# Image transformer: five score banks and two general banks instead of four and three

## The chip, the cores and the metric

The kernel runs on one core of a Trainium2 chip. The metric is the device time of one execution in microseconds (us), the median of several runs. The core has a matrix engine (TensorE, PE in the profile), a vector engine (VectorE, DVE), a scalar engine (ScalarE, ACT), GpSimd (POOL), and SyncE (SP), which here only issues transfers. Matmul results land in PSUM, which this kernel divides into 8 banks of 128 partitions x 512 fp32 values.

## The reference

An image transformer (4 layers) works on 32 images of 197 tokens of width 128; its output, joined with 77 text tokens per image, then goes through an attention, a mixture of experts, a dilated attention and a second mixture of experts. The change concerns the image transformer alone:

```
for i in range(DEPTH):                       # 4
    y = layernorm(h, ln1_w[i], ln1_b[i])
    q, k, v = split(y @ qkv_w[i] + qkv_b[i]) # 8 heads of 16
    attn = softmax(einsum('bhnd,bhmd->bhnm', q, k) * scale, axis=-1)
    o = einsum('bhnm,bhmd->bhnd', attn, v)
    h = h + (o @ proj_w[i] + proj_b[i])
    y = layernorm(h, ln2_w[i], ln2_b[i])
    y = gelu(y @ fc1_w[i] + fc1_b[i])
    h = h + (y @ fc2_w[i] + fc2_b[i])
```

## The kernel before

`build` runs the phases one after the other, each with its own block of five engine programs. The image transformer is the call of `attention_phase` with the tag "vit": T=197 tokens per image in nt=2 tiles, groups of G=4 images (g = 0 to 3), 8 rounds per layer and 4 layers, so N=32 rounds (index k). Since nt*T = 394 <= 512, this call has `wide` true. The second call, tag "att" (274 tokens), has `wide` false.

The order of the work is written out as a list of events on a clock of ticks (`order_of`). All engines walk the same list, each doing its part of an event. A round begins every PER = 36 ticks, and the work of four rounds overlaps: in round k stand the query, key and value projections of k, the first score pass of k-1 (its last part) and k, the second score pass of k-1, and the MLP of k-2 and k-3. Events that write a PSUM bank:

- Score banks `SB`, one per score job: "s" (PE L357, scores of one head in both tiles, read by DVE's row maximum L614) and "st" (PE L370, transposed scores minus the maximum, read by ACT's exponential L495 into `vit_PR`). Each image has 8 of either. From tick 4 to tick 13 and from tick 18 to tick 35 of a round the two kinds alternate, one of each per tick; ticks 0 to 3 have "s" only, ticks 14 to 17 "st" only.
- General banks `GB`, ten uses per image: "yT" and "y2T" (transposes L330, read by ACT L449), "qk" (L338, read by ACT L481), "v" (L345, read by DVE L604), "m" (maxima transposed, L379, read by DVE L632), "o" (L406, read by DVE L641 and L642), "oT" (L417, ACT L511), "proj" (L423, DVE L660), "fc1" (L430, two GELUs of ACT L518, with a table load before the first and one after the last, L525) and "fc2" (L438, added to H by DVE L668).
- "pv" (L395) multiplies the exponentials by the values into bank 4, read by ACT L503.

Both rings are handed out in the order of the list: the n-th general use gets bank n % NGB (`use`), the n-th score job bank n % 4 (`suse`). Before PE fills a bank again it waits on `gfree` or `sfree` until the reader of the former content is done, so a general use waits for the reader three general uses back, and a score job for the reader four score jobs back. PE takes its events strictly in order: while it waits for a bank, everything behind it in the list waits too, score jobs included. DVE and ACT also go in order.

Off PE the maxima ("m") go by way of DVE's copy to `vit_MT` and 3 transfers (SP L313) into QS; queries and keys are split by POOL and spread by 12 transfers per image (SP L307, event "stack") into QS and KS. PE's first "s" of an image waits for these 12, its first "st" for the 3.

Of the kernel before, what the change touches and what calls it, by code (L numbers as in the profile page):

```python
# [70 lines left out]
def attention_phase(nc, tag, H, tokens, group, layers, w, ident, identb, mask_in):  # L71
# [7 lines left out]
    wide = nt * T <= 512  # L79
# [58 lines left out]

    order = order_of()
    two = 1 if wide else 2  # L140
    NGB = 3 if wide else 2
    needs = {"yT": 1, "qk": two, "v": 1, "m": 1, "o": two, "oT": 1, "proj": 1, "y2T": 1, "fc1": 1, "fc2": 1}
    use, uses = {}, 0
    for ev, k, g, _ in order:
        for i in range(needs.get(ev, 0)):
            use[ev, k, g, i] = (uses % NGB, uses // NGB)
            uses += 1
    scores = [x for x in order if x[0] in ("s", "st")]
    suse = {(ev, k, j): (u % 4, u // 4) for u, (ev, k, g, j) in enumerate(scores)}

    with ExitStack() as ctx:
        sems = Semaphores(nc, ctx)
# [4 lines left out]
        def signal(name):  # L157
            return sems.take(f"{tag}_{name}")
# [44 lines left out]
        nm = sb("nm", [P, 2 * G * nt])  # L203
        tmp = sb("tmp", [P, 2 * G * nt])
        banks = [ctx.enter_context(nc.psum_tensor(f"{tag}_ps{i}", [P, 512], F32)) for i in range(8)]
        SB, GB = banks[0:4], banks[8 - NGB:8]
        OB = [banks[4][:, 0:T], banks[4][:, 2 * P:2 * P + T]] if wide else [banks[4][:, 0:T], banks[5][:, 0:T]]

        scr = nc.dram_tensor(f"{tag}_scr", (G, P, 2, 3, T), BF16).ap()

        gready = [signal(f"gready{i}") for i in range(NGB)]
        gfree = [signal(f"gfree{i}") for i in range(NGB)]
        z_ready = signal("z_ready")
# [8 lines left out]
        spilled = [signal(f"spilled{g}") for g in range(G)]  # L222
        stacked = [signal(f"stacked{g}") for g in range(G)]
        m_stacked = [signal(f"m_stacked{g}") for g in range(G)]
        sready = [signal(f"sready{i}") for i in range(4)]
        sfree = [signal(f"sfree{i}") for i in range(4)]
        mp_ready = signal("mp_ready")
        mT_ready = signal("mT_ready")
        pv_done = signal("pv_done")
# [1944 lines left out]
def build(nc, d, out):  # L2174
# [3 lines left out]
    with ExitStack() as ctx:  # L2178
# [13 lines left out]
        with nc.sbuf_tensor("H", [P, BATCH, 2, P], F32) as H:  # L2192
            embed_phase(nc, H, hA, dict(conv=d["conv_w"], base=d["emb_base"], pos=d["pos"], W=d["txt_W"],
                                        idx=d["idx"], table=d["table"], vocab=d["table"].shape[0],
                                        x=d["x"]), ident)
            attention_phase(nc, "vit", H, IMAGE, 4, 4,
                            dict(qkv=d["vit_qkv"], proj=d["vit_proj"], cols=d["vit_cols"], rows=d["vit_rows"],
                                 bvm=d["vit_bvm"], fc1=d["vit_fc1"], fc2=d["vit_fc2"]), ident, identb, d["mask_image"])
            final_norm_phase(nc, H, hA, d["norm_wb"])
        with nc.sbuf_tensor("H3", [P, BATCH, 3, P], F32) as H:  # L2200
            move_phase(nc, "in0", H, Geometry(TOKENS), hA, False)
            attention_phase(nc, "att", H, TOKENS, 2, 1,
                            dict(qkv=d["att_qkv"], proj=d["att_proj"], cols=d["att_cols"], rows=d["att_rows"],
                                 bvm=d["att_bvm"]),
                            ident, identb, d["mask_all"])
            move_phase(nc, "out0", H, Geometry(TOKENS), hB, True)
# [135 lines left out]
```

## Time and profile before

| what | value |
|---|---|
| median of 3 runs | 5298.21 us (5289.97 to 5306.24) |
| the profiled execution | 5297.24 us, of which its span is 5295.4 us |
| image transformer | about 184 to 1855 us of the span: 1671 us |
| one round in its steady part | 52.31 us (818.59 to 870.90), PE busy 43.09, DVE 36.49, ACT 35.81 |

The profile is of one execution. A timeline row gives the start of a group of instructions (us from the span's start), how long it took, the engine, the source line, the operation with its output and inputs, their count, and in brackets the idle time of the engine before it with what ended it. A round is recognised by the first "fc1" (L430) of the round; the one looked at closely begins at 818.59. In this text "fc1 g1" means the event fc1 for image 1 of its group.

### The profile page before, as it was taken

The page shows a single profiled execution, that of the slowest core. Times are in us where ns is not written, and L with a number is a line of the kernel's source. Part 1 is how long each engine was busy: PE and PEld are TensorE (multiplying, and loading weights), DVE is VectorE, ACT ScalarE, POOL GpSimd, SP SyncE. Part 2 cuts the span into 40 slices and gives each one's busy share as a digit, 9 for nine tenths or more (in the row PEclk, how much of TensorE's full clock was granted, in tenths as well). Part 3 has the DMA queues.
Part 4 walks back from the last instruction along what each step waited for, and adds up shares of the span by engine and source line. Part 5 has one row for each costly group of instructions (what it writes and reads, how often), then busy time and mean ns, then how long its engine had stood idle before and what let it go on. Part 6 is the DMA issues. An engine that isn't in the chain of part 4 may idle for free. (4 is left out here: it accounts for less than half of the span.)

```text
span 5295.4 us, 99252 instructions
## 1 busy us (share of the span) xinstructions
PE 4012.9 (76%) x31045; PEld 2929.0 (55%) x31045; DVE 3493.1 (66%) x11084; ACT 2130.0 (40%) x5155; POOL 2355.0 (44%) x2960
## 2 busy tenths in 40 slices
PE   9578887888888813888856698869999999983560
PEld 9456665666666611444434598536666666653550
DVE  3676666667676654777737543768888888875332
ACT  1376767666767711555634455311111111100220
POOL 2233333333333311222205655726666666656547
PEclk9799999999999955888977899979999999995785
DMA  6332333233323203222234222220000000012332
GB/s 202 74 77 69 72 74 74 70 72 76 74 68 74 58 23 92 60 62 65 61 81 145 64 70 64 77 81 4 5 4 5 4 5 4 5 37 76 101 108 76
DMA packets 506462, 333.05 MB, mean 63 GB/s; under 512 B 263041, under 2 KB 465233, under 8 KB 503393
## 3 DMA queue, kind: packets, MB, share of 16 engines
q1 hardware_dynamic: 483489, 284.71, 20.8%
q0 software_dynamic: 20224, 41.00, 2.7%
q8 instruction: 258, 4.23, 0.3%
q14 instruction: 251, 2.06, 0.1%
q10 hardware_dynamic: 2240, 1.05, 0.1%
HBM read 208.37 MB, written 116.52 MB: 61 GB/s over the span
## 5 line engine op out<-in xcount | busy, mean ns | idle before, releaser
L1741 PE MATMUL dil_ps<-dil_AT,dil_spread 128*128 128x274 f32 (+9 forms) x2496 | 703.6, 393 | 47.0 <-DVE dil_AV L1904 43.7
L614 DVE TENSOR_REDUCE vit_Mx<-vit_ps 128x2 f32<-128x394 f32 x1024 | 564.8, 565 | 262.9 <-PE vit_ps L357 224.7
L1803 POOL TENSOR_TENSOR dil_AV<-dil_AV 128x548 f32<-128x548 f32 (+8 forms) x288 | 402.5, 1398 | 459.8 <-DVE dil_AV L1904 455.3
L538 POOL CAST vit_parts<-vit_qk 128x197 bf16<-128x197 f32 x256 | 82.0, 351 | 1159.3 <-ACTq L487 1120.6
L495 ACT ACTIVATE vit_PR<-vit_ps 128x394 f32<-128x394 f32 x1024 | 480.1, 497 | 284.4 <-PE vit_ps L370 246.2
L1741 PEld LDWEIGHTS dil_ps<-dil_AT,dil_spread 128*128 128x128 f32 x2496 | 425.0, 190 | 251.1 <-issue 133.6
L1904 DVE TENSOR_TENSOR dil_AV<-dil_ps,dil_vpad 128x274 f32<-128x274 f32 (+9 forms) x1248 | 473.7, 409 | 116.2 <-PE dil_ps L1741 102.5
L357 PE MATMUL vit_ps<-vit_KS,vit_QS 96*128 96x197 bf16 x2048 | 361.8, 261 | 130.9 <-DMA vit_KS<-vit_scr 80.5
L1872 DVE TENSOR_TENSOR dil_PR<-dil_q,dil_kpad 128x1096 f32<-128x1096 f32 (+5 forms) x416 | 458.4, 1121 | 3.5 <-ACT dil_kpad L1770 3.1
L370 PE MATMUL vit_ps<-vit_QS,vit_KS 99*128 99x197 bf16 x2048 | 346.6, 257 | 100.0 <-ACT vit_PR L495 80.3
L614 DVE TENSOR_REDUCE att_Mx<-att_ps 128x1 f32<-128x274 f32 x768 | 316.7, 439 | 150.1 <-PE att_ps L357 130.0
L940 POOL DMA_INDIRECT moe_zs<-moe_Z,moe_slot x276 | 265.3, 961 | 246.1 <-DVE moe_slot L1302 162.9
L495 ACT ACTIVATE att_PR<-att_ps 128x274 f32<-128x274 f32 x768 | 278.8, 399 | 181.3 <-PE att_ps L370 160.8
L1809 POOL TENSOR_TENSOR dil_AV<-dil_AV 128x274 f32<-128x274 f32 (+4 forms) x320 | 323.1, 1010 | 25.1
L968 POOL DMA_INDIRECT moe_Z<-moe_ys,moe_slot x276 | 262.9, 952 | 103.1 <-issue 82.3
L370 PEld LDWEIGHTS vit_ps<-vit_QS,vit_KS 99*128 99x128 bf16 x2048 | 165.9, 101 | 245.3 <-ACT vit_PR L495 130.8
L357 PE MATMUL att_ps<-att_KS,att_QS 96*128 96x274 bf16 x768 | 232.5, 310 | 68.3 <-DVE att_Mx L614 42.0
L357 PEld LDWEIGHTS vit_ps<-vit_KS,vit_QS 96*128 96x128 bf16 x2048 | 172.4, 101 | 201.9 <-DMA vit_KS<-vit_scr 94.3
L370 PE MATMUL att_ps<-att_QS,att_KS 99*128 99x274 bf16 x768 | 227.7, 307 | 51.6 <-ACT att_PR L495 42.2
L538 POOL CAST att_parts<-att_qk 128x274 bf16<-128x274 f32 x64 | 24.6, 414 | 527.0 <-ACTq L487 527.0
L456 ACT ACTIVATE vit_Z<-H,vit_nm,vit_rs 128x128 f32<-128x128 f32 x512 | 222.9, 486 | 85.8 <-DVE vit_nm L596 81.7
L395 PE MATMUL vit_ps<-vit_PR,vit_VA 128*32 128x197 f32 x4096 | 244.9, 360 | 1.4 <-ACT vit_PR L495 1.2
(324 smaller groups left out, 9283.4 us busy)
## 6 DMA issues: line engine op xcount, KB each, us to landing
vit_scr<-vit_parts SPq DMA_DIRECT2D x128, 295.5 KB, 2.5
vit_QS<-vit_scr SPq DMA_DIRECT2D x768, 49.2 KB, 2.3
vit_KS<-vit_scr SPq DMA_DIRECT2D x768, 49.2 KB, 2.4
emb_XI<-in_x SPq DMA_DIRECT2D x16, 1182.0 KB, 8.4
att_scr<-att_parts SPq DMA_DIRECT2D x32, 411.0 KB, 2.8
att_QS<-att_scr SPq DMA_DIRECT2D x192, 68.5 KB, 2.7
att_KS<-att_scr SPq DMA_DIRECT2D x192, 68.5 KB, 3.0
moe_xs<-moe_zs SPq DMA_DIRECT2D x152, 64.0 KB, 1.8
```

Of the source, the lines that this page charges most:

```text
L357: mm = e.matmul(SB[b][:, i * T:(i + 1) * T], QS[0:96, q, g, h, geo.start[t]:geo.start[t] + P], KS[0:96, q, g, h, :], start=True, stop=True)
L370: mm = e.matmul(SB[b][:, i * T:(i + 1) * T], KS[0:99, q, g, h, geo.start[t]:geo.start[t] + P], QS[0:99, q, g, h, :], start=True, stop=True)
L395: mm = e.matmul(OB[h // 4][SLOT * (h % 4):SLOT * (h % 4 + 1), :], VA[:, q, g, t, h, :], PR[:, (k * J + i) % SLOTS, at:at + T], start=(t == ...
L495: e.activation(PR[:, i % SLOTS, :], SB[b][:, 0:JW], ACT.Exp, scale=HD ** -0.5)\
L614: e.tensor_reduce(Mx[:, g, ts[0]:ts[-1] + 1, h], SB[b][:, 0:JW].rearrange("p (t k) -> p t k", k=T), AX.X, ALU.max).then_inc(sfree[b], 1)
L940: e.indirect_dma_start(zs, bass.IndirectOffsetOnAxis(ap=slot[0:n, t, k:k + 1], axis=0), Z[0:n, s % ZR, t - s * SG, :], None).then_inc(scat ...
L968: e.indirect_dma_start(YG[0:n, g % YGR, i // 2, k, :], None, ys, bass.IndirectOffsetOnAxis(ap=slot[0:n, t, k:k + 1], axis=0))\
L1741: e.matmul(BB[j % BBS][:, c:T], spread[:, FOUR * gr + slot, :], AT[:, g % 2, s, c:T], start=True, stop=True).then_inc(b_ready, 1)
L1803: e.tensor_tensor(pairs[:, :, 0, c:T], pairs[:, :, 0, c:T], pairs[:, :, 1, c:T], ALU.add)\
L1809: e.tensor_tensor(av[:, 0, c:T], av[:, 0, c:T], av[:, 2, c:T], ALU.add).then_inc(quad_ready, 1)
L1872: ins = e.tensor_tensor(buf[:, x:x + n, c:T], qg[:, c:T].unsqueeze(1).to_broadcast([P, n, T - c]), windows(kpad, g % RING, o, n, step, c), ...
L1904: e.tensor_tensor(AV[:, quad % AVS, i % FOUR, c:T], BB[j % BBS][:, c:T], vpad[:, g % RING, at + c:at + T], ALU.mult).then_inc(av_ready, 1)
```

## The change

For a wide phase (the image transformer) the general ring shrinks from three banks (5, 6, 7) to two (6, 7), and bank 5 joins the score ring, which grows from four (0 to 3) to five (0 to 3 and 5). The 14 semaphores of the rings stay 14. For the other attention the numbers stay at four score and two general banks. The other phases are untouched.

```diff
     order = order_of()
     two = 1 if wide else 2
-    NGB = 3 if wide else 2
+    NGB, NSB = 2, 5 if wide else 4
...
     scores = [x for x in order if x[0] in ("s", "st")]
-    suse = {(ev, k, j): (u % 4, u // 4) for u, (ev, k, g, j) in enumerate(scores)}
+    suse = {(ev, k, j): (u % NSB, u // NSB) for u, (ev, k, g, j) in enumerate(scores)}
...
-        SB, GB = banks[0:4], banks[8 - NGB:8]
+        SB, GB = banks[0:4] + banks[5:5 + NSB - 4], banks[6:8]
...
-        sready = [signal(f"sready{i}") for i in range(4)]
-        sfree = [signal(f"sfree{i}") for i in range(4)]
+        sready = [signal(f"sready{i}") for i in range(NSB)]
+        sfree = [signal(f"sfree{i}") for i in range(NSB)]
```

No instruction is added, removed or moved on any engine; only the banks, and with them the waits, differ. On PE, at the start of a round (ticks 0 to 3, where the four fc1 stand), the banks before (`vit_ps5` is bank 5) were:

```order
L430 MATMUL vit_ps5<-vit_y2T,vit_W1 128x197 x2
L417 MATMUL vit_ps6<-ident,vit_ON 128x128 x2
L357 MATMUL vit_ps2<-vit_KS,vit_QS 128x197 x2
L330 MATMUL vit_ps7<-ident,vit_Z 128x128 x2
L430 MATMUL vit_ps5<-vit_y2T,vit_W1 128x197 x2
L379 MATMUL vit_ps6<-identb,vit_Mp 24x128 x2
L357 MATMUL vit_ps3<-vit_KS,vit_QS 128x197 x2
L430 MATMUL vit_ps7<-vit_y2T,vit_W1 128x197 x2
```

and in the changed kernel, at the same place:

```order
L430 MATMUL vit_ps6<-vit_y2T,vit_W1 128x197 x2
L417 MATMUL vit_ps7<-ident,vit_ON 128x128 x2
L357 MATMUL vit_ps5<-vit_KS,vit_QS 128x197 x2
L330 MATMUL vit_ps6<-ident,vit_Z 128x128 x2
L430 MATMUL vit_ps7<-vit_y2T,vit_W1 128x197 x2
L379 MATMUL vit_ps6<-identb,vit_Mp 24x128 x2
L357 MATMUL vit_ps0<-vit_KS,vit_QS 128x197 x2
L430 MATMUL vit_ps7<-vit_y2T,vit_W1 128x197 x2
```

The rows stand in the same order. Before, the second fc1 took the bank of the first; now it is the transpose ahead of it (yT, L330) that takes it, and the third fc1 takes the bank of the second. Further on in the same round (ticks 5 to 9), PE before:

```order
L357 MATMUL vit_ps3<-vit_KS,vit_QS 128x197 x2
L438 MATMUL vit_ps5<-vit_W2,vit_hid 128x128 x4
L370 MATMUL vit_ps0<-vit_QS,vit_KS 128x197 x2
L357 MATMUL vit_ps1<-vit_KS,vit_QS 128x197 x2
L417 MATMUL vit_ps6<-ident,vit_ON 128x128 x2
L370 MATMUL vit_ps2<-vit_QS,vit_KS 128x197 x2
L357 MATMUL vit_ps3<-vit_KS,vit_QS 128x197 x2
L330 MATMUL vit_ps7<-ident,vit_Z 128x128 x2
L438 MATMUL vit_ps5<-vit_W2,vit_hid 128x128 x4
```

and changed:

```order
L357 MATMUL vit_ps3<-vit_KS,vit_QS 128x197 x2
L438 MATMUL vit_ps6<-vit_W2,vit_hid 128x128 x4
L370 MATMUL vit_ps5<-vit_QS,vit_KS 128x197 x2
L357 MATMUL vit_ps0<-vit_KS,vit_QS 128x197 x2
L417 MATMUL vit_ps7<-ident,vit_ON 128x128 x2
L370 MATMUL vit_ps1<-vit_QS,vit_KS 128x197 x2
L357 MATMUL vit_ps2<-vit_KS,vit_QS 128x197 x2
L330 MATMUL vit_ps6<-ident,vit_Z 128x128 x2
L438 MATMUL vit_ps7<-vit_W2,vit_hid 128x128 x4
```

The order is again the same. Now the transpose yT (L330) takes the bank of the fc2 in the second row, where before the next fc2 did; the score jobs go round five banks instead of four.

## Rows read from the trace of the kernel before

**Rows 1.** The page, part 1: busy us, share of the span, instructions of each engine.

```profile
PE 4012.9 (76%) x31045; PEld 2929.0 (55%) x31045; DVE 3493.1 (66%) x11084; ACT 2130.0 (40%) x5155; POOL 2355.0 (44%) x2960
```

**Rows 2.** Windows: stretch, its length, busy us by engine, PEclk, DMA share, GB/s.

```profile
184.00:1855.00 1671.00, 1359.49 (x12672) 1017.77 (x12672) 1157.75 (x3912) 1128.36 (x2611) 581.97 (x1132) 0.93 0.31 72
818.59:870.90 52.31, 43.09 (x402) 31.90 (x401) 36.49 (x124) 35.81 (x85) 18.50 (x36) 0.93 0.31 73
822.80:826.20 3.40, 3.40 (x25) 2.01 (x24) 0.89 (x3) 1.61 (x5) 0.00 (x0) 0.51 0.56 109
851.00:859.80 8.80, 7.00 (x76) 4.51 (x75) 6.25 (x17) 8.07 (x21) 5.30 (x10) 1.00 0.36 73
```

**Rows 3.** Waits of PE, 184 to 1880 us: us in total, times, longest us.

```profile
PE vit_ps L357 <- DMA vit_KS<-vit_scr: 80.5, 54, 11.2
PE vit_ps L370 <- ACT vit_PR L495: 80.3, 155, 1.0
PE vit_ps L430 <- ACT vit_hid L518: 55.5, 30, 1.9
PE vit_ps L357 <- DVE vit_Mx L614: 48.2, 62, 1.4
```

**Rows 4.** Timeline of PE at the start of the round: start, us, what.

```profile
819.67 0.38 PE L330 MATMUL vit_ps<-ident,vit_Z 128*128 128x128 f32 x2
821.94 0.91 PE L430 MATMUL vit_ps<-vit_y2T,vit_W 128*128 128x197 f32 x4 [1.89 <-ACT vit_hid L518]
...
823.39 1.57 PE L430 MATMUL vit_ps<-vit_y2T,vit_W 128*128 128x197 f32 x4
...
827.88 0.61 PE L423 MATMUL vit_ps<-vit_Wp,vit_OT 128*128 128x128 f32 x4
...
828.50 0.63 PE L345 MATMUL vit_ps<-vit_Wv,vit_yT 128*128 128x128 f32 x4
```

**Rows 5.** Timeline of ACT, the start of the round and one row further on.

```profile
821.06 0.74 ACT L518 ACTIVATE vit_hid<-vit_ps,vit_colsA 128x197 f32<-128x197 f32 x2
821.91 0.38 ACT L511 ACTIVATE vit_OT<-vit_ps 128x256 f32<-128x256 f32 x1
...
823.06 0.74 ACT L518 ACTIVATE vit_hid<-vit_ps,vit_colsA 128x197 f32<-128x197 f32 x2
...
827.48 0.74 ACT L481 ACTIVATE vit_qk<-vit_ps,vit_colsA 128x197 f32<-128x197 f32 x2 [0.49 <-PE vit_ps L338]
828.34 0.74 ACT L518 ACTIVATE vit_hid<-vit_ps,vit_colsA 128x197 f32<-128x197 f32 x2
...
851.02 0.73 ACT L481 ACTIVATE vit_qk<-vit_ps,vit_colsA 128x197 f32<-128x197 f32 x2
```

**Rows 6.** Timeline of DVE: proj and fc2 added to H, and o read.

```profile
828.62 0.42 DVE L660 TENSOR_TENSOR H<-vit_ps,H 128x256 f32<-128x256 f32 x1 [0.66 <-PE vit_ps L423]
...
835.94 0.42 DVE L668 TENSOR_TENSOR H<-vit_ps,H 128x256 f32<-128x256 f32 x1
...
850.03 0.42 DVE L642 TENSOR_TENSOR vit_ON<-vit_ps,vit_RD 128x256 f32<-128x256 f32 x1
```

**Rows 7.** Timeline of PE further on in the round.

```profile
833.97 0.34 PE L357 MATMUL vit_ps<-vit_KS,vit_QS 96*128 96x197 bf16 x2 [1.06 <-DVE vit_Mx L614]
...
835.29 0.34 PE L357 MATMUL vit_ps<-vit_KS,vit_QS 96*128 96x197 bf16 x2 [0.58 <-DVE vit_Mx L614]
...
836.51 2.05 PE L438 MATMUL vit_ps<-vit_W,vit_hid 128*128 128x128 f32 x8 [0.66 <-DVE H L668]
...
849.54 0.86 PE L338 MATMUL vit_ps<-vit_yT,vit_Wqk 128*128 128x197 f32 x4
...
856.80 0.34 PE L370 MATMUL vit_ps<-vit_QS,vit_KS 99*128 99x197 bf16 x2 [0.95 <-ACT vit_PR L495]
...
860.59 0.34 PE L357 MATMUL vit_ps<-vit_KS,vit_QS 96*128 96x197 bf16 x2 [0.66 <-DMA vit_KS<-vit_scr]
```

**Rows 8.** Timeline of SP: the last six of an image's 12 transfers.

```profile
855.91 2.80 SPq L307 DMA_DIRECT2D vit_KS<-vit_scr  x6
```

## The prediction

> **What bounds the kernel now.** I read the page's busy shares first: PE is the busiest engine over the whole program, at 76% [rows 1]. The change touches the image transformer alone, so I read its windows next. There PE works 1359 of 1671 us, with DVE at 1158 and ACT at 1128, and one steady round of 52.31 us holds 43.09 us of PE work, so about 9.2 us of PE idleness [rows 2]. No engine is full. The round is set by PE's fixed order together with the waits inside it. The waits of PE say which they are: 80.3 us end with ACT's exponential and 48.2 us with DVE's row maximum, both of them the readers of score banks; 55.5 us end with the GELU, reader of a general bank, in 30 places, that is once a round; 80.5 us end with the spread transfers of queries and keys [rows 3]. So the score ring stands for 128.5 us of waiting, which is what a fifth bank can reach, and the general ring for far less at three banks. The question is what it costs at two.
>
> For that I go through one round, the one that begins at 818.59, and ask at each general use: when had the reader two uses back finished, against when PE started here? Where that reader ended later than PE's start, the change adds a wait. A reader's end to PE's start costs 0.14 us after ACT or DVE in the rows where PE was kept waiting by it (GELU ends 821.06 + 0.74 = 821.80, PE starts 821.94) [rows 4, 5]; I use that throughout. All delays below are of the changed round against the same round before, both begun at 818.59.
>
> **The GELU place, ticks 0 to 3.** Before, fc1 g1 waited for the first GELU, which has the table load ahead of it. Now the transpose yT ahead of it has that bank, so PE stops at 819.67 instead and goes on at 821.94, late by 2.27 us [rows 4, 5]. The 1.89 us at fc1 g1 go in return. But fc1 g1 now comes behind the transpose and needs the bank of oT, which ACT leaves at 821.91 + 0.38 = 822.29; with a handshake it starts near 822.45, late by 0.5. Its GELU ran from 823.06 to 823.80, and shifts by 0.5 to end at 824.30. That bank is now the one of fc1 g2, which starts at 824.44 instead of 823.39: **late by 1.05** [rows 4, 5]. From here PE is the late one (ACT waited 0.49 us for qk, for one), so all follows by 1.05. Then proj, at 827.88, needs the bank that qk leaves at 827.48 + 0.74 = 828.22, shifted to 829.27; with the handshake 829.41, **late by 1.53**. And v, at 828.50, needs the bank of the last GELU, 829.08 + 1.05 + 0.14 = 830.27, **late by 1.77** [rows 4, 5].
>
> **The DVE place, ticks 5 to 9.** DVE starts a long unbroken piece of work with proj's addition at 828.62; that start is late by 1.53, and so is what follows on DVE [rows 6]. Before, PE stopped three times for DVE here: 1.06, 0.58 and 0.66 us, in sum 2.30 [rows 7]. With five banks the first two stops, at score jobs, go. The third does not: yT stands ahead of fc2 g2 and now needs the bank of fc2 g1, whose addition ends at 835.94 + 0.42 = 836.36, shifted to 837.89. yT starts at 838.03, and fc2 g2 one transpose (0.2 us) later at 838.25 instead of 836.51: **late by 1.74** [rows 6, 7]. The fifth score bank has let PE run ahead only to stop at a general bank. This is the point of the argument: PE's lead is set by the shortest ring that it meets.
>
> **The place after the statistics, ticks 18 to 28.** proj of the next image waits for qk's reader as above, by my reading 0.2 us, so PE and DVE are late by 1.96. DVE reads o, behind its chain of small operations, until 850.03 + 0.42 = 850.45 [rows 6]. qk, which PE started at 849.54, now needs that bank: 850.45 + 1.96 + 0.06 is 852.47, late by 2.93 [rows 7]. ACT reads qk 0.1 us after PE's 0.86 us, at 853.43 instead of 851.02: late by 2.41. From there ACT is full, 8.07 of 8.80 us [rows 2, 5]. PE's stops on the exponential there (0.95 us the longest [rows 7]) shrink, since PE is now late itself, but PE comes out behind ACT, one score job (0.18 us) further ahead of it than before: **late by 2.23**. That 0.18 us is all that the fifth bank earns where the reader is the bound. Two more general uses (y2T and oT) cost up to 0.6 us each, but stand ahead of stops of 0.66 us for transfers [rows 7] and of the exponential, which absorb them. The transfers themselves start behind DVE's copy of the maxima, and are late by DVE's 1.96: SP issues the last six from 855.91 to 858.71, and PE starts on them at 860.59 [rows 7, 8]. So they cap nothing and save nothing beyond this.
>
> **The sum.** The round ends late by about 2.2 us. No later general use of it has its reader two back ending after PE's start, so this carries into the next. With the 30 rounds that show the GELU stop [rows 3] it is 30 x 2.2 = 66 us on the profiled execution's own 5297.24, or 5363; that execution lies 1 us from the median of the runs, so I change nothing for it, and round to 5360. Bounds for a round: at the least 0.5 us, where only the shift of fc1 g1 stays and stops behind it absorb the rest; at the most the waits add up with nothing absorbed, 1.77 + 0.2 + 0.98 + 0.6 = 3.6 us, with 0.98 what qk adds. That is 15 to 108 us, 5312 to 5405. I take the value from the walk, since each of its links is a pair of rows.
>
> **A rule of the skill beside this.** At the score banks PE waits 128.5 us for their readers at a depth of four [rows 3]. The Trainium skill, Perfetto Trace Analysis, section Matmuls, has independent matmul groups rotate through different PSUM banks, so that evacuation by ACT or DVE overlaps the next group's matmuls. Read for the score jobs it is for the change (5235 by the first rival below), read for the general ones it is against it; by the rows above, the general ones weigh more.
>
> **The rivals.** First, **the fifth score bank pays and the kernel is faster.** All 128.5 us of score stops [rows 3] go and the general waits cost the walk's 66: 5297 - 128.5 + 66 = 5235. For it: the 30 or so places with a stop near 1 us. It decides the case only if the readers have slack right behind each stop; ACT's 8.07 of 8.80 us and DVE's unbroken piece speak against that [rows 2, 6]. In part it would give 5260 to 5280. Chance 0.08.
>
> Second, **no change**: the transfers' stops of 80.5 us, 2.7 a round [rows 3], and the score stops take up nearly all of the new waits, which leaves under 0.5 us a round, 5297 + 30 x 0.3 = 5306. It needs the transfers not to be late with DVE, while they stand behind its copy. Chance 0.11.
>
> Third, **PE's clock falls more often.** After the 1.89 us stop at fc1 g1, PE's granted clock was 0.51 of full speed, its 1.2 GHz level, from 822.80 to 826.20, with PE busy all the time; over the phase it was 0.93 [rows 2, 4]. More idleness gathered in one place can bring one more such stretch a round; PE does in 3.4 us what takes 1.7 at 2.4 GHz, so up to 1.7 us a round on top of 2.2: 5297 + 30 x 3.9 = 5414. Chance 0.14. The Trainium skill, TensorE: Matmul & The Clock Gate, section "A second HAM failure mode: psum-queue depth-cycling", tells of such a kernel, in which cycling through PSUM banks left PE idle briefly and often enough for the clock to go to and fro.
>
> That the change doesn't do what it says can't well be: the banks of every row are fixed when the program is built.
>
> **How the numbers follow.** Chances: the walk, 5315 to 5400, 0.65; faster 0.08; no change 0.11; the clock, 5400 to 5440, 0.14; the rest, above 5440, 0.02. The range from 5303 to 5425 takes in the walk with its bounds, about half of the no-change case and two thirds of the clock's. A measurement of this kernel can tell about 0.3%, or 16 us, from no change. Faster by more than that: 0.08, within it 0.12, slower 0.80.
>
> **What would show it.** In the changed kernel the stop of fc1 (L430) on the GELU should be gone, and in its place, 30 times, a stop of about 2.1 us at L330 on ACT's GELU, with a second one, near 0.7 us, at L430. L330 should also wait for DVE's addition L668, and L338 for DVE's L642. Waits of L357 for L614 should nearly vanish, and those of L370 for L495 shrink to under half. A steady round should take 54 to 55 us. The phases after the image transformer should take the same time. The prediction is wrong if the steady round is at or under 52.3 us, if the L330 stops are there but the L614 and L495 stops give more back than they cost, or if the clock over the phase leaves 0.93.

## The result, and the profile after

The changed kernel takes 5383.6 us (median of 4 runs, 5382.18 to 5384.66) against 5300.68 us before in the same comparison: a ratio of 1.0159, 95% interval 1.0141 to 1.0176. That is 83 us slower; 5360 was forecast. The profiled execution took 5382.18 us, 85 us more than the one before.

All of it lies in the image transformer. Windows of the kernel before, ahead of that phase, in it and behind it, then the same three of the changed kernel (stretch, length, busy us by engine, PEclk, DMA share, GB/s):

```profile
0.00:165.00 165.00, 124.74 (x1152) 124.50 (x1152) 63.41 (x172) 27.02 (x67) 31.08 (x36) 0.92 0.59 172
165.00:1880.00 1715.00, 1381.62 (x12800) 1036.95 (x12800) 1174.13 (x3974) 1148.38 (x2656) 592.72 (x1152) 0.93 0.30 71
1880.00:5295.00 3415.00, 2506.57 (x17093) 1767.54 (x17093) 2255.61 (x6940) 954.55 (x2434) 1731.18 (x1772) 0.85 0.19 54
```

```profile
0.00:165.00 165.00, 124.27 (x1152) 124.03 (x1152) 63.51 (x172) 27.42 (x68) 31.16 (x36) 0.93 0.59 172
165.00:1965.00 1800.00, 1438.88 (x12800) 1065.37 (x12800) 1173.67 (x3972) 1151.27 (x2655) 594.15 (x1152) 0.91 0.29 68
1965.00:5380.00 3415.00, 2503.65 (x17093) 1764.16 (x17093) 2258.01 (x6940) 956.30 (x2434) 1737.18 (x1772) 0.85 0.19 54
```

The phase is 85 us longer with the same instructions, and the 3415 us behind it are unchanged. The surprise stands in PE's column: of the 85 us, PE was **busy** for 57 us more (1438.88 against 1381.62) and idle for only 28 us more. The same 12800 matmuls took longer, at a granted clock of 0.91 instead of 0.93. The clock explains only a part of that, as the table of the clock below shows. DVE and ACT were busy as before.

The waits of PE in the changed kernel (us in total, times, longest), to be held against [rows 3]:

```profile
PE vit_ps L330 <- ACT vit_hid L518: 68.0, 29, 2.3
PE vit_ps L330 <- DVE H L668: 57.8, 29, 2.0
PE vit_ps L357 <- DMA vit_KS<-vit_scr: 44.1, 36, 4.8
PE vit_ps L357 <- ACT vit_PR L495: 33.3, 78, 1.0
PE vit_ps L330 <- ACTq L514: 23.4, 29, 0.8
PE vit_ps L379 <- ACTq L452: 16.7, 29, 0.8
PE vit_ps L338 <- DVE vit_ON L642: 15.7, 21, 1.2
...
PE vit_ps L370 <- DVE vit_Mx L614: 6.4, 28, 0.6
```

The score stops went from 128.5 us to about 40 (L357 on L495 and L370 on L614; with five banks a job of one kind waits for a reader of the other). Every stop that the walk named is there: the transpose L330 on the GELU, L330 on DVE's addition L668, L338 on DVE's L642. The transfers' stops shrank, 80.5 to 44.1 us.

The round that answers to the walk's begins at 836.26. Timeline of PE, to be held against [rows 4, 7]:

```profile
839.85 0.41 PE L330 MATMUL vit_ps<-ident,vit_Z 128*128 128x128 f32 x2 [2.34 <-ACT vit_hid L518]
840.40 0.91 PE L430 MATMUL vit_ps<-vit_y2T,vit_W 128*128 128x197 f32 x4
...
842.23 1.45 PE L430 MATMUL vit_ps<-vit_y2T,vit_W 128*128 128x197 f32 x4 [0.43 <-ACT vit_hid L518]
843.60 1.54 PE L395 MATMUL vit_ps<-vit_PR,vit_VA 128*32 128x197 f32 x16
...
847.46 0.68 PE L423 MATMUL vit_ps<-vit_Wp,vit_OT 128*128 128x128 f32 x4 [0.32 <-ACT vit_qk L481]
...
848.23 0.71 PE L345 MATMUL vit_ps<-vit_Wv,vit_yT 128*128 128x128 f32 x4
...
856.17 0.66 PE L330 MATMUL vit_ps<-ident,vit_Z 128*128 128x128 f32 x2 [2.02 <-DVE H L668]
```

Measured from the round's start, yT comes 3.59 us in (1.08 before), fc1 g2 5.97 (4.80), proj 11.20 (9.29) and v 11.97 (9.91). The walk's delays were 2.27, 1.05, 1.53 and 1.77; these are 2.51, 1.17, 1.91 and 2.06. The stop at L330 is 2.34 us where I wrote about 2.1, the second at L430 0.43 where I wrote 0.7. So against that one round before, the walk was nearly right. Over many rounds it was not: as a mean over 27 rounds (the 6th to the 32nd), fc1 g2 is late by 1.69 us, proj by 2.99 and v by 3.18. The windows of the GELU place below show why.

### The profile page after: what moved, and what is told of

Same layout as the page of the kernel before. It is cut to its first block and busy times, and to the rows that moved or that the text cites. A ratio compares the mean times of both kernels' runs of the same rounds, so it can differ in the third digit from the quotient of the medians.

```text
span 5380.3 us, 99252 instructions
## 1 busy us (share of the span) xinstructions
PE 4066.8 (76%) x31045; PEld 2953.6 (55%) x31045; DVE 3495.2 (65%) x11084; ACT 2135.0 (40%) x5155; POOL 2362.5 (44%) x2960
## 3 DMA queue, kind: packets, MB, share of 16 engines
q14 instruction: 252, 2.06, 0.1%
q10 hardware_dynamic: 2240, 1.05, 0.1%
## 5 line engine op out<-in xcount | busy, mean ns | idle before, releaser
L614 DVE TENSOR_REDUCE vit_Mx<-vit_ps 128x2 f32<-128x394 f32 x1024 | 565.4, 566 | 327.6 <-PE vit_ps L357 289.9
L495 ACT ACTIVATE vit_PR<-vit_ps 128x394 f32<-128x394 f32 x1024 | 480.2, 497 | 288.6 <-PE vit_ps L370 250.7
L357 PE MATMUL vit_ps<-vit_KS,vit_QS 96*128 96x197 bf16 x2048 | 362.6, 261 | 87.5 <-DMA vit_KS<-vit_scr 53.3
L614 DVE TENSOR_REDUCE att_Mx<-att_ps 128x1 f32<-128x274 f32 x768 | 316.9, 439 | 147.2 <-PE att_ps L357 127.2
L370 PE MATMUL vit_ps<-vit_QS,vit_KS 99*128 99x197 bf16 x2048 | 344.1, 256 | 25.3 <-DVE vit_Mx L614 6.4
L495 ACT ACTIVATE att_PR<-att_ps 128x274 f32<-128x274 f32 x768 | 279.2, 399 | 180.1 <-PE att_ps L370 159.2
L357 PE MATMUL att_ps<-att_KS,att_QS 96*128 96x274 bf16 x768 | 231.9, 310 | 69.3 <-DVE att_Mx L614 42.1
L370 PE MATMUL att_ps<-att_QS,att_KS 99*128 99x274 bf16 x768 | 226.8, 306 | 52.0 <-ACT att_PR L495 43.1
L357 PEld LDWEIGHTS vit_ps<-vit_KS,vit_QS 96*128 96x128 bf16 x2048 | 178.0, 101 | 147.0 <-DMA vit_KS<-vit_scr 64.5
L330 PE MATMUL vit_ps<-ident,vit_Z 128*128 128x128 f32 x512 | 108.6, 296 | 196.2 <-ACT vit_hid L518 68.0
L456 ACT ACTIVATE vit_Z<-H,vit_nm,vit_rs 128x128 f32<-128x128 f32 x512 | 222.8, 486 | 84.6 <-DVE vit_nm L596 80.5
L370 PEld LDWEIGHTS vit_ps<-vit_QS,vit_KS 99*128 99x128 bf16 x2048 | 172.7, 101 | 145.0 <-issue 124.0
```

The source lines that it names most:

```text
L357: mm = e.matmul(SB[b][:, i * T:(i + 1) * T], QS[0:96, q, g, h, geo.start[t]:geo.start[t] + P], KS[0:96, q, g, h, :], start=True, stop=True)
L370: mm = e.matmul(SB[b][:, i * T:(i + 1) * T], KS[0:99, q, g, h, geo.start[t]:geo.start[t] + P], QS[0:99, q, g, h, :], start=True, stop=True)
L456: a = e.activation(out[:, t, :], h[:, t, :], ACT.Identity, scale=rs[:, at + t:at + t + 1], bias=nm[:, at + t:at + t + 1])
L495: e.activation(PR[:, i % SLOTS, :], SB[b][:, 0:JW], ACT.Exp, scale=HD ** -0.5)\
L614: e.tensor_reduce(Mx[:, g, ts[0]:ts[-1] + 1, h], SB[b][:, 0:JW].rearrange("p (t k) -> p t k", k=T), AX.X, ALU.max).then_inc(sfree[b], 1)
```

## The experiments

All ratios are to the kernel before, run beside them.

**The general ring alone.** Three general banks become two, the score ring keeps four.

```diff
-    NGB = 3 if wide else 2
+    NGB, NSB = (2, 4) if wide else (2, 4)
...
-        SB, GB = banks[0:4], banks[8 - NGB:8]
+        SB, GB = (banks[0:4], banks[6:8]) if wide else (banks[0:4], banks[6:8])
```

> The general ring shrinks to two banks, the score ring stays at four; bank 5 is unused. Theory (the general waits are the cost, the fifth score bank earns 0.2 to 0.4 us a round): 5384 to 5400 us, that is 0 to 16 us above the changed kernel. Rival (the fifth bank gives back a good part of the 128 us of score stops, and the general ring costs correspondingly more than the walk says): 5420 us or more.

Measured: 5376.47 us, ratio 1.0150 (1.0128 to 1.0171), below the 5384 to 5400 of the theory and far from the rival's 5420. The changed kernel stands at 1.0159 (1.0141 to 1.0176). The fifth score bank earns nothing that can be measured. Its waits show why: the score stops are there again (100 us), but the stops at general banks are shorter by about as much, above all L330 on L668, 24.6 us against 57.8.

```profile
PE vit_ps L330 <- ACT vit_hid L518: 54.8, 29, 2.1
PE vit_ps L370 <- ACT vit_PR L495: 52.6, 113, 1.0
PE vit_ps L357 <- DVE vit_Mx L614: 47.8, 89, 1.1
...
PE vit_ps L330 <- DVE H L668: 24.6, 28, 0.9
```

**The added waits of ticks 0 to 3 alone.** The rings are those of before; the general uses named in a set also wait for the reader two uses back.

```diff
             if n > 0:
                 e.wait_ge(gfree[b], n)
+            if key in two_back and (key[0], key[2]) in {("yT", 0), ("fc1", 1), ("m", 1), ("fc1", 2), ("qk", 0), ("fc1", 3), ("proj", 2), ("v", 0)}:
+                pb, pn = use[two_back[key]]
+                e.wait_ge(gfree[pb], pn + 1)
```

> Rings as before (four and three); only the eight general uses of ticks 0 to 3 (yT g0, fc1 g1, m g1, fc1 g2, qk g0, fc1 g3, proj g2, v g0) also wait for the reader two uses back. Theory of the walk: late by 1.77 us at v, 1.5 to 1.7 us a round at the end, 30 x 1.6 = 48 us, so 5345 to 5355 us. Rival (most of the cost arises at the later places, behind qk and y2T): under 5325 us. Rival (the clock): over 5365 us, with more half-clock stretches in the profile.

Measured: 5369.15 us, ratio 1.0129 (1.0104 to 1.0154). Eight waits a round, in one place, carry 73 us of the 83, more than the walk gave them, and in the direction of the clock's rival. Yet PE's stops in that place are only 25 us more than before (the lines of this kernel are 5 higher, so L335, L435 and L428 are L330, L430 and L423): 61.6 + 11.4 + 7.2 = 80.2, against 55.5 [rows 3].

```profile
PE vit_ps L335 <- ACT vit_hid L523: 61.6, 29, 2.3
...
PE vit_ps L435 <- ACT vit_hid L523: 11.4, 33, 2.1
...
PE vit_ps L428 <- ACT vit_qk L486: 7.2, 23, 0.3
```

**All other added waits alone.** The same edit with `not in`.

> The complement: rings as before; every general use of the image transformer except the eight of ticks 0 to 3 also waits for the reader two uses back. Theory of the walk: without the GELU place these waits cost about 0.2 at proj, 0.5 to 1 at qk, the rest is absorbed: 0.5 to 0.8 us a round, 5315 to 5325 us. Rival (the later places carry the cost): 5350 us or more.

Measured: 5293.19 us, ratio 0.9996 (0.9985 to 1.0008): no change, where the walk had 5315 to 5325. The stops are there all the same, in the same size as in the kernel with four and two banks (the line numbers of this kernel are 5 higher):

```profile
PE vit_ps L435 <- ACT vit_hid L523: 49.6, 30, 1.9
PE vit_ps L375 <- ACT vit_PR L500: 48.5, 96, 1.0
...
PE vit_ps L335 <- DVE H L673: 24.5, 28, 0.9
PE vit_ps L343 <- DVE vit_ON L647: 21.7, 24, 1.2
PE vit_ps L384 <- ACTq L457: 17.1, 30, 0.8
```

Over 60 us of new stops (the last three rows) did not change the time. They stand ahead of old ones, of DVE's additions, of the transfers and of the exponential, which become shorter by as much (L370 on L495, here L375, from 80.3 to 48.5 us; the transfers from 80.5 to 51.2). A second part may be the clock. In this kernel the time at 1.2 GHz fell as well, in PE's busy time from 230 to 199 us (table below), and up to half of those 31 us, about 15 us or 0.5 us a round, can have paid for the waits. So this run does not show that the waits are free at an equal clock, and the walk's 0.5 to 0.8 us a round for them stays open here. No run filled these stops.

**Where the clock was low.** To see what the GELU place costs, I cut the trace at the first matmul of ticks 0 and 5 of six rounds in a row. Kernel before, then changed:

```profile
765.89:775.05 9.16, 7.27 (x65) 6.03 (x63) 4.71 (x16) 7.68 (x19) 0.99 (x3) 1.00 0.48 107
818.59:829.31 10.72, 8.83 (x64) 6.80 (x63) 4.70 (x16) 7.67 (x19) 0.98 (x3) 0.84 0.33 75
870.97:880.12 9.15, 7.27 (x65) 6.03 (x63) 4.70 (x16) 7.67 (x18) 0.99 (x3) 1.00 0.37 78
922.85:932.00 9.15, 7.27 (x65) 6.04 (x63) 4.71 (x16) 7.67 (x19) 0.99 (x3) 1.00 0.34 70
975.48:986.17 10.69, 8.80 (x65) 6.83 (x63) 4.71 (x16) 7.68 (x19) 0.93 (x3) 0.84 0.32 66
1028.78:1037.94 9.16, 7.28 (x65) 6.05 (x63) 4.71 (x16) 7.68 (x19) 0.99 (x3) 1.00 0.34 69
```

```profile
782.78:795.24 12.46, 9.45 (x64) 6.72 (x63) 5.33 (x18) 8.62 (x19) 1.68 (x4) 0.86 0.46 110
836.26:849.12 12.86, 9.63 (x64) 6.84 (x63) 5.34 (x18) 8.62 (x19) 1.68 (x4) 0.87 0.24 48
892.50:906.38 13.88, 11.06 (x64) 7.82 (x63) 5.34 (x18) 8.63 (x19) 1.68 (x4) 0.75 0.23 46
949.08:961.95 12.87, 9.64 (x65) 6.86 (x63) 5.35 (x18) 8.63 (x19) 1.68 (x4) 0.87 0.25 51
1005.45:1017.90 12.45, 9.49 (x65) 6.97 (x63) 5.14 (x18) 8.63 (x19) 1.64 (x4) 0.86 0.25 50
1060.10:1074.12 14.02, 11.06 (x65) 7.81 (x63) 5.33 (x18) 8.63 (x19) 1.68 (x4) 0.76 0.22 45
```

Before, the clock was full here in four rounds of six, and the place took 9.16 us. In the other two it fell to 1.2 GHz for a part, and the place took 10.7. The walk's round, 818.59, is one of these two. In the changed kernel the clock falls here in all six, and the place takes 12.5 to 14.0 us. Over 27 rounds it fell here in 10 before and in 26 changed. The next table is my own sum over the trace's clock records: the time at 1.2 GHz per round, as a mean over these 27 rounds, and in the last column, for the whole phase, how much of that time lay inside the kernel's own matmuls. The last three kernels are described further on.

| kernel | ticks 0 to 4 | ticks 9 to 13 | whole round | in PE's busy time, whole phase |
|---|---|---|---|---|
| before | 1.26 us | 4.25 | 7.08 | 230 us |
| changed | 4.42 | 1.64 | 8.85 | 293 |
| four and two | 4.42 | 2.06 | 7.71 | 251 |
| added waits, ticks 0 to 3 | 5.06 | 2.90 | 9.73 | 311 |
| added waits, all others | 0.88 | 3.00 | 5.94 | 199 |
| changed, filled | 0 | 2.61 | 5.69 | 199 |
| before, filled | 0 | 3.61 | 6.32 | 202 |
| three and four | 0 | 0 | 3.54 | 141 |

The same event at full clock, from the kernel before:

```profile
847.86 0.88 PE L395 MATMUL vit_ps<-vit_PR,vit_VA 128*32 128x197 f32 x16
```

At 1.2 GHz pv (L395) takes 1.54 us (843.60 in the changed kernel) where it takes 0.88 here, so at most half of such busy time is lost; that is an estimate from these rows. The 63 us more in the changed kernel are then worth up to 32 of the 57 us that PE was busy longer. The other 25 us or so are not the clock, and which matmuls they belong to was not traced.

**Keeping PE at work inside the stop.** Ahead of yT g0's bank wait, the changed kernel also waits for the (long free) bank of the next score job and does 19 transposes of the identity into it. They are extra work, overwritten by that job.

```diff
+                fill = {("yT", 0): 19} if wide else {}
...
+                        nev, nk, ng, nj = next(x for x in order[at:] if x[0] in ("s", "st"))
+                        b, n = suse[nev, nk, nj]
+                        if n > 0:
+                            e.wait_ge(sfree[b], n)
+                        for _ in range(fill[ev, g]):
+                            e.transpose(SB[b][:, 0:P], ident[:, :], ident[:, :])
```

> The changed kernel, with 19 transposes of the identity into a free score bank just ahead of yT g0's bank wait (once a round, about 2.0 us of PE work inside a stop of 2.34 us); the score job after it overwrites them. Theory (the extra cost over the walk is the half clock that follows the stop: 4.4 us of it in ticks 0 to 4 of a round, against 1.3 before): the granted clock stays at full in ticks 0 to 4, and 1.3 to 2.2 us a round are saved, 5384 - 40 to 66 = 5318 to 5344 us. Rival (the waits alone are the cost): 5375 to 5390 us, with the clock up and the time the same.

Measured: 5348.72 us, ratio 1.0093 (1.0077 to 1.0110). Adding 19 useless transposes a round makes the kernel 35 us faster, a little less than the 40 to 66 expected. The intervals do not meet: 1.0077 to 1.0110 filled, 1.0141 to 1.0176 unfilled.

**The same in the kernel before**, with `fill = {("fc1", 1): 16}`, inside its stop at fc1 g1:

> The kernel before, with 16 such transposes just ahead of fc1 g1's bank wait (about 1.7 us of PE work inside a stop of 1.88 us). Theory: only 1.3 us of half clock a round stand in ticks 0 to 4, so it saves at most 0.6 us a round here, 5280 to 5296 us, and the distance between the filled changed kernel and this one is 45 to 60 us, the walk's waits. Rival (the clock has no part in the change): the distance stays at 80 us or more.

Measured: 5282.55 us, ratio 0.9963 (0.9949 to 0.9976), 16 us faster, as expected. The windows of ticks 0 to 4 of the two, filled changed kernel first, two rounds of each:

```profile
832.34:843.63 11.29, 10.13 (x83) 8.07 (x82) 5.33 (x18) 8.62 (x19) 1.68 (x4) 1.00 0.28 56
886.75:898.05 11.30, 10.14 (x84) 8.08 (x82) 5.34 (x18) 8.63 (x19) 1.68 (x4) 1.00 0.29 57
```

```profile
812.83:821.98 9.15, 9.01 (x81) 7.78 (x79) 4.70 (x16) 7.67 (x19) 0.98 (x3) 1.00 0.37 92
865.63:874.79 9.16, 9.02 (x81) 7.79 (x79) 4.71 (x16) 7.68 (x19) 0.99 (x3) 1.00 0.34 69
```

With the clock full in both, the GELU place takes 11.3 us against 9.15, 2.14 us more. That is the price of the waits at this place; the walk had 1.77. The mean of the six windows above is 13.1 us changed and 9.7 before, 3.4 us more: the rest, 1.3 us, is the clock. Over the whole kernel the two filled ones lie 5348.72 - 5282.55 = 66 us apart, against 83 unfilled. So the waits are worth about 66 us, where 45 to 60 was expected, and the clock adds about 17 (by the ratios, 1.0093 - 0.9963 is 69 us and 1.0159 is 84, which leaves 15). The 66 us stand well clear of the noise, but the 17 are rough: the intervals of the three ratios together are worth about 15 us either way. The profiled executions give 26: from its first to its last matmul the phase takes 1798 against 1713 us unfilled, and 1765 against 1706 filled.

**The first wait alone**: only yT g0 also waits for the GELU of fc1 g0.

> The kernel before, with one added wait a round: yT g0 also waits for the GELU of fc1 g0 (the reader two uses back). The stop ends at the same moment as before, the transpose comes after it instead of ahead. Theory of the walk: 0.2 to 0.4 us a round, 5302 to 5310 us. Rival (the stop being a little longer and earlier brings the half clock into ticks 0 to 4 in most rounds): 1.5 us a round or more, 5340 us or more, with over 3 us of half clock in ticks 0 to 4 of a round.

Measured: 5319.00 us, ratio 1.0041 (1.0022 to 1.0060), between the two expectations. At v the round is late by 0.34 us (mean of 27 rounds), which is 10 us in 30 rounds, as the walk has it. The other half goes together with more time at 1.2 GHz, 9.10 us per round instead of 7.08, though most of that stands not in ticks 0 to 4 (1.64 us), where the rival put it, but later in the round. That the clock is its cause was not tested.

**The other seven waits of ticks 0 to 3**, without yT's:

> The kernel before, with the added waits of ticks 0 to 3 on the reader two uses back except that of yT g0: fc1 g1, m g1, fc1 g2, qk g0, fc1 g3, proj g2, v g0. With the transpose ahead of the stop as before, fc1 g2 waits for the second GELU until 823.94 instead of 823.39 in the round of the walk (+0.55), proj for qk's reader (+0.5) and v for the last GELU (+0.2). Theory: 1.2 us a round, and the waits add up to e2: 20 us for yT's alone (e8, 5319) and 35 to 50 us for these, 5330 to 5345 us. Rival (they cost only together with yT's, by a stop long enough to bring the half clock): under 5315 us.

Measured: 5363.40 us, ratio 1.0114 (1.0092 to 1.0136), above both expectations. I had left out of that sum that fc1 g1 waits for oT's reader also without yT's wait. It starts 0.58 us late, fc1 g2 1.20 us late, and v 2.67 us late, with 3.03 us at 1.2 GHz in ticks 0 to 4. Without the wait that the walk put first, these seven cost 65 us of the 73. The two parts, 20 and 65 us, add up to 85, but the three intervals are too wide to say that the waits overlap.

**The change in the other direction**: three score banks (0 to 2), four general banks (3, 5, 6, 7).

```diff
+    NGB, NSB = (4, 3) if wide else (2, 4)
...
+        SB, GB = (banks[0:3], [banks[3]] + banks[5:8]) if wide else (banks[0:4], banks[6:8])
```

> The change in the other direction: three score banks (0 to 2) and four general banks (3, 5, 6, 7). Theory: the GELU stop of fc1 g1 (55 us over the phase) goes for the most part, since it comes from fc1 g1 taking the bank of fc1 g0, but score jobs now wait for the reader three back, the other kind one and a half ticks earlier, and the stops on L495 and L614 (128 us) grow; sum 5290 to 5340 us. Rival (general banks are what the kernel lacks): 5250 us or less. Rival (three score banks throttle it): over 5360 us.

Measured: 5266.01 us, ratio 0.9937 (0.9915 to 0.9958). This version beats both kernels, 30 us under the one before, and falls between the theory (5290 to 5340) and its rival (5250 or less). Its score stops are the largest of all, 177 us in the first and third of these rows, and that costs less than the general waits did:

```profile
PE vit_ps L357 <- ACT vit_PR L495: 124.5, 192, 1.3
PE vit_ps L357 <- DMA vit_KS<-vit_scr: 70.2, 42, 9.6
PE vit_ps L370 <- DVE vit_Mx L614: 52.0, 123, 1.3
PE vit_ps L379 <- ACT vit_hid L518: 38.4, 29, 1.3
```

The GELU stop is shorter (38.4 us at L379 against 55.5 at L430), and there is no time at 1.2 GHz in ticks 0 to 13 of a round; over a whole round it is 3.54 us, half of before. The gain seems to lie there: in this phase PE is idle for 325 us against 332 before, but busy for 1358 against 1382. Of its busy time 141 us were at 1.2 GHz against 230, which by the estimate above is worth up to 44 us, more than the whole gain. So this division of the banks stops PE hardly less; by the estimate it wins because the clock stays up after its stops, which was not tested apart.

**That version with 11 transposes ahead of m g1**, inside its own GELU stop:

> Three score and four general banks, with 11 such transposes ahead of m g1's bank wait (about 1.2 us inside a stop of 1.34 us). There is no half clock in ticks 0 to 13 of that kernel, so the theory expects nothing: 5260 to 5275 us. Rival (filling a stop keeps the clock up later in the round too, where 2.4 us of half clock stand in ticks 20 to 25): 5250 us or less.

Measured: 5267.40 us, ratio 0.9946 (0.9927 to 0.9966), the same as without. Where the stop is not followed by a lower clock, filling it gives nothing.

## Why the prediction was right, and what was mis-sized

The direction, the place and the size within the range came out: 83 us slower where 62 was forecast, the ratio within 1.0141 to 1.0176. But one term of the sum was left out, and one of the prediction's own signs of being wrong came: the clock over the phase left 0.93 and was 0.91.

- **The GELU place.** Shown: its waits alone give 73 us. At full clock they cost 2.14 us a round here, where the walk had 1.77.
- **The fifth bank earns next to nothing.** Shown by the kernel with four and two banks, at 1.0150 against 1.0159. PE's lead was used up at the next general bank: the stops at L357 on L614 went, and L330 on L668 grew to 2.02 us in one piece.
- **The DVE place and the one after the statistics.** The stops came where named. In the filled pair, where the clock is nearly the same, the changed round is late by 2.14 us behind the GELU place and by 1.92 at its end, so the later places add nothing to it; the walk had 1.77 and 2.2, 0.4 more. Alone these waits did not change the time (0.9996), with up to 15 us that the clock may have given back. One sum of the walk here is not by its own rule: it takes 0.06 us from DVE's end to qk's start, where it had said 0.14 throughout, which would make qk 0.08 us later.
- **The sum of the waits, 2.2 us a round or 66 us.** The two kernels whose clock stays full in ticks 0 to 4 are 66 us apart; their rounds, first fc1 to first fc1 as a mean over 28 rounds, take 54.11 and 52.19 us, 1.92 apart. Unfilled it is 55.13 and 52.54, 2.59 apart, where 54 to 55 was forecast for the changed one. The agreement is partly luck, as the GELU place was put too low and the later places too high.
- **The step that failed is the clock's term, set to zero.** It was kept as a rival of its own at up to 1.7 us a round, as all or nothing. In fact it came in part. Time at 1.2 GHz rose from 1.26 to 4.42 us in ticks 0 to 4 and fell from 4.25 to 1.64 in ticks 9 to 13; over the whole round it rose from 7.08 to 8.85, 1.8 us more. Filling prices this at about 17 us in the difference of the medians and 26 in the profiled executions. A likely cause of the error is the choice of the round. The walk compared against one that had the half clock in the GELU place already (0.51 from 822.80 to 826.20 [rows 2]), where 17 of 27 had it not. Windows of several rounds would have shown that from the profile before.

Of the rivals, "faster" is refuted by the result, and the kernel with four and two banks shows why; "no change" came for the later places alone. The third rival's mechanism, that more idleness in one place brings more time at the lower clock, is shown by the filled kernels. The Trainium skill, TensorE: Matmul & The Clock Gate, section "A second HAM failure mode: psum-queue depth-cycling", tells of a kernel whose clock went to and fro because PE idled briefly and often between matmul groups as it cycled through PSUM banks; the trace agrees that the clock goes to and fro after waits for banks, with PEclk 0.75 to 0.87 in the GELU place of all six rounds, though here it is one stop of 2.34 us a round.

What stays open: why filling saves the changed kernel 35 us and not the 1.8 us a round (54 us) that its GELU place loses to the clock. In the filled one 2.61 us at 1.2 GHz stand in ticks 9 to 13 (1.64 without), so a part came back later; how much that costs was not tried. Open is also what makes up the 25 us of longer busy time that the clock does not explain.

## What to carry to other kernels

When two rings of buffers serve one in-order engine, its lead is used up by the ring that is exhausted first. Here the bank was worth more in the ring behind the GELU with its table load, whose reader is slow to return it, than in the ring whose stops sum up highest. A stop counted in the waits is no cost until it is clear what stands behind it and what the clock does after it: 60 us of new stops did not change the time here, and 25 us more of stopping in one place cost 73. Before a walk through one period is trusted, look at the same stretch in several periods, the granted clock among its columns.

## What was not expected of the hardware

A stop of PE of about two microseconds at one place changed the clock of what came after. The stop of 1.89 us in the kernel before was followed by the full clock in 17 of 27 rounds; in the changed kernel, where it is longer and stands one event earlier, that was so in 1 of 27. There a stop of 2.34 us was followed by matmuls at 1.2 GHz: fc1 g2 took 1.45 us and pv 1.54, where pv takes 0.88 at full clock. With the same stop filled by useless transposes, the clock stayed at 2.4 GHz in ticks 0 to 4 of all rounds, and the kernel became 35 us faster. Filling also took 16 us from the kernel before, and nothing from the one with four general banks, which had no lower clock there.
